# Table stores of two middle passes issued from ScalarE's queue instead of the sync engine's

**Trace summary.** The page is one execution under the profiler, slowest core; times in us unless marked ns, Lnnn a source line. Parts: engine busy times, 40 slices in busy tenths (PEclk is TensorE's granted clock), DMA queues, the critical chain, the costliest instruction groups (busy, mean ns, idle before and its releaser), DMA issues. The chain is left out here.

```text
span 10010.0 us, 146301 instructions
## 1 busy us (share of the span) xinstructions
PE 7709.4 (77%) x36512; PEld 5428.8 (54%) x36512; DVE 6209.0 (62%) x15413; ACT 1504.9 (15%) x3731; POOL 5189.2 (52%) x5339
## 2 busy tenths in 40 slices
PE   0009997888878888788878887788888858888899
PEld 0005552333333333688874474477768847777666
DVE  7989996766767777555544454457873334444454
ACT  0001113333300000000001121123330011111121
POOL 0007706666667777677767717726667710000565
PEclk9999998989989999555559968868985556666899
DMA  1018995666656566322224463346764422222465
GB/s 42 13 21 297 323 335 201 229 229 229 229 192 224 213 222 220 97 60 61 60 58 114 118 183 90 94 122 158 178 170 129 127 64 59 56 55 55 127 161 142
DMA packets 1505284, 1440.56 MB, mean 144 GB/s; under 512 B 1092401, under 2 KB 1213170, under 8 KB 1505194
## 3 DMA queue, kind: packets, MB, share of 16 engines
q1 hardware_dynamic: 807210, 1016.75, 30.7%
q10 hardware_dynamic: 527744, 231.26, 8.8%
q0 software_dynamic: 170240, 191.58, 8.4%
HBM read 505.45 MB, written 941.88 MB: 145 GB/s over the span
## 5 line engine op out<-in xcount | busy, mean ns | idle before, releaser
L2247 DVE TENSOR_TENSOR fl_y<-fl_y_ps,fl_by 128x384 f32<-128x384 f32 x2352 | 1174.2, 550 | 679.7 <-PE fl_y_ps L2240 669.2
L2240 PE MATMUL fl_y_ps<-wy,fl_xt 64*128 64x384 f32 x4704 | 1191.6, 561 | 30.3 <-ACT fl_xt L2587 29.3
L1996 POOL DMA_INDIRECT fm_far<-PT,fm_idx x448 | 434.0, 969 | 1477.9 <-DMA fm_feat<-win_feat 1348.7
L1146 POOL DMA_INDIRECT f_far<-T,f_idx x896 | 866.8, 967 | 508.8 <-issue 259.5
L2488 POOL DMA_INDIRECT fl_far<-Y,fl_idx x896 | 866.0, 967 | 492.1 <-issue 252.4
L2491 POOL DMA_INDIRECT fl_near<-Y,fl_rec x896 | 864.1, 964 | 277.1 <-issue 276.2
L2508 PE MATMUL fl_agg_ps<-fl_band_b,fl_near 128*64 128x384 f32 (+2 forms) x2240 | 668.0, 421 | 273.6 <-DMA fl_near<-Y,fl_rec 271.4
L1174 PE MATMUL f_agg_ps<-f_band_m,f_far 128*64 128x256 f32 (+2 forms) x2240 | 639.3, 423 | 255.6 <-DMA f_far<-T,f_idx 215.2
L2508 PE MATMUL fl_agg_ps<-fl_band_f,fl_far 128*64 128x256 f32 (+2 forms) x2240 | 663.9, 433 | 195.5 <-DMA fl_far<-Y,fl_idx 152.6
L2240 PEld LDWEIGHTS fl_y_ps<-wy,fl_xt 64*128 64x128 f32 x4704 | 500.1, 202 | 561.7 <-DVE fl_y L2247 255.0
L2690 PE MATMUL fl_agg_ps<-fl_far,fl_band_f 128*128 128x64 f32 x2240 | 571.6, 426 | 162.7 <-DMA fl_near<-Y,fl_rec 153.4
(11 more groups left out here) (340 smaller groups left out, 14020.0 us busy)
## 6 DMA issues: line engine op xcount, KB each, us to landing
Y<-fl_y SPq DMA_DIRECT2D x112, 4032.0 KB
Y<-y_y SPq DMA_DIRECT2D x56, 4032.0 KB
KV<-ct_qkv ACTq DMA_DIRECT2D x56, 896.0 KB
fl_dst<-win_dst SPq DMA_DIRECT2D x56, 512.0 KB
fq_dst<-win_dst SPq DMA_DIRECT2D x56, 512.0 KB
f_own<-T SPq DMA_DIRECT2D x112, 224.0 KB
f_scale<-dinv_row SPq DMA_DIRECT2D x112, 224.0 KB
UT<-f_ut ACTq DMA_DIRECT2D x56, 448.0 KB
```

What stands on the lines that cost most here:

```text
L1146: pool.indirect_dma_start(out=far[h][:, k], out_offset=None, in_=g.T0[:], in_offset=bass.IndirectOffsetOnAxis(ap=idx[h][:, 0, k:k + 1], ax ...
L2240: return nc.tensor.matmul(y_ps[u % banks][:], xt[r0:r1, bass.ts(q % BT, P)], weights[r0:r1, c * YC:(c + 1) * YC], start=True, stop=True)
L2247: return nc.vector.tensor_tensor(y[:, q, part], y_ps[u % banks][:], by[:, part], ALU.add)
```

**Old kernel.**

| what | before |
|---|---|
| median of 3 runs | 10002.9 us (10000.5 to 10012.92) |
| profiled execution | 10011.86 us, span 10010.0 us |
| granted TensorE clock, whole span | 0.8 |
| busy: PE, DVE, POOL, ACT | 77%, 62%, 52%, 15% |
| layer 0's expansion stores issued | from 1575 us, its pass's last ones by 2812 us |
| layer 1's pass | some 2830 to 4040 us |

**Reference program.**

```python
dst = jnp.concatenate([edge_index[0], edge_index[1]])
src = jnp.concatenate([edge_index[1], edge_index[0]])
grp = jnp.concatenate([edge_type, edge_type + R])          # R = 9
seg = dst * G + grp                                        # G = 18
x = emb                                                    # [50000, 64]
for l in range(3):
    xs = x[src]
    A = jax.ops.segment_sum(xs, seg, num_segments=N * G).reshape(N, G, E)
    h = jnp.einsum('nge,gef->nf', A, weights[l]) + cnt @ biases[l]
    x = jax.nn.relu(h) if l + 1 < 3 else h
```

**Modification.**

`store(n, h)` is issued by ScalarE's sequencer, not by the sync engine's. It was issued after the loads of supertile n + 2 and ahead of those of n + 3; it is now issued after the rectification of supertile n + 1, with the same wait for the expansion of supertile n. The sync engine keeps the loads and the final waits.

```diff
         @block.sync
         def _(sp):
-            def store(n, h):
-
-                sp.wait_ge(s.taken.sem, s.taken.at(NU * (n + 1))).then_inc(g.sp_gate, 1)
-                sp.dma_start(node_rows(dest, n), y[h][:]).then_inc(s.stored[h].sem, 16)
-
             def pair(i):
                 for h in range(2):
                     j = 2 * i + h
...
-                    if started(j - 2):
-                        store(j - 2, h)
             sp.dma_start(by[:], ...)
             turns(sp, NJ // 2, pair)
-            store(NJ - 2, 0)
-            store(NJ - 1, 1)
...
         def _(act):
+            def store(n, h):
+
+                act.wait_ge(s.taken.sem, s.taken.at(NU * (n + 1)))
+                act.dma_start(node_rows(dest, n), y[h][:]).then_inc(s.stored[h].sem, 16)
+
             def pair(i):
                 for h in range(2):
+                    j = 2 * i + h
                     if counting:
-                        count(2 * i + h, h, i)
-                    rectify(2 * i + h, h)
+                        count(j, h, i)
+                    rectify(j, h)
+                    if started(j - 1):
+                        store(j - 1, 1 - h)
             turns(act, NJ // 2, pair)
+            store(NJ - 1, 1)
```

**Outcome.** Change in run time: -1.7%.

| what | before | after |
|---|---|---|
| median | 10006.76 us (4 runs) | 9836.67 us (4 runs, 9828.5 to 9839.55) |
| ratio, 95% interval | 1 | 0.9829 (0.9812 to 0.9846) |
| profiled execution: time, span | 10011.86, 10010.0 us | 9828.5, 9826.0 us |
| granted TensorE clock, whole span | 0.8 | 0.808 |

What follows compares the result with a forecast made beforehand. GpSimd's gathers were taken to bound the two middle passes; four fifths of the removable 191 us wait, about 153 us, off 10003 us gave 9850 us, between 9805 and 9925 us in 8 cases of 10.

Steps and rivals of the forecast that it cites:

- Which engine paces the passes: In two middle passes, 56 supertiles each, GpSimd's gathers set the pace: sixteen gathers of a supertile in 20.04 us.
- The wait as a load standing behind the store: GpSimd's wait for the 8 KB record load, queued behind the 4,032 KB store: 232.9 us over both passes, 191.0 us removable.
- the factor of four fifths: Share of GpSimd's 191 us wait in the two middle passes expected to come back: 191 x 0.8, about 153 us.
- TensorE as the next limit: In the middle passes TensorE would be over 90% busy in a 20.04 us supertile, so not all 191 us returns.
- Gathers slowed by the store, the part said to stay: Part of TensorE's 267.6 us wait for gathered near rows comes from gathers slowed by the store, and stays.
- The way to no gain: Near rows' late landing paces TensorE; freed 191 us becomes waits for gathered rows, time near 10005 us; within 0.2%: 0.09.
- ScalarE has room for the store: ScalarE, taking over the store, is busy 474 of 1220 us in the first middle pass, 36 of 1200 in the second.

**Why the prediction was right, and which term was too small.**

**Main cause.** In the kernel before, the sync engine queued a 4,032 KB table store just ahead of the next loads, so an 8 KB record load that GpSimd needs for its next sixteen gathers was in use only some 15 us after its issue. GpSimd sets the pace of both passes and waited 191 us in all for these records. With the store in another queue this wait is 4 us, GpSimd's idle time before the gathers of the two passes fell by 174.7 us (769.2 to 594.5), the two passes got 174.6 us shorter, and the kernel went from 10006.8 to 9836.7 us. What counts is the order within a queue: with all transfers left on the sync engine's queue and only the loads put ahead of the store, the kernel took 9840.9 us; with all of them on ScalarE's queue and the store ahead, it took 10025.5 us, where the kernel before took 10024.5 us beside them.

**Which engine paces the passes: right.** The prediction took GpSimd's sixteen gathers of a supertile, 20.04 us, for the floor. The passes now take 20.3 and 20.2 us a supertile, and what is left of GpSimd's idle time, but for the openings of the passes, is the 0.30 us that stands between any two gathers.

**The wait as a load standing behind the store: right.** It was read from three rows, the store's issue, the load's issue 3 us later, and GpSimd's first gather 15 us after that. With the loads issued on their own queue, but only once the store had landed, the wait was back as well (276 us) and the kernel took 10086.5 us.

The Trainium skill, "DMA: Bandwidth & Descriptors", section "Queues, rings and completion order", says that the sync engine and ScalarE each own one row of rings on the same 16 DMA engines, that a DMA engine takes a ring's descriptors in order, and that it goes round robin between rows by the packet. These runs agree on the rows and the order: behind the store in either row the records were late (191 and 214 us of waiting), in the other row or ahead of the store they weren't (4 and 2 us). The turn by the packet itself is shown by no run here.

**The size: too small by 17 to 22 us, in the factor of four fifths.** The prediction let only four fifths of the 191 us come back, 153 us, for fear that TensorE could not keep a supertile in 20.04 us. The passes got 174.6 us shorter and the medians 170 us. Two things were off, and they partly cancel. The 191 us was too large a bound: the profile counts into each of the 79 waits the 0.30 us that stands between any two gathers, so some 24 us of it could not go and some 167 us could. And nothing was held back: all of the 167 us came back, and some 7 us more from gathers whose longer idle time (up to 2.0 us before, at most 0.8 us after) the profile puts down to GpSimd's own issue. The same count gives the two passes their shares: 140.1 us in 49 waits before makes some 125 us in layer 0, which got 125.0 us shorter; 50.8 us in 30 waits makes some 42 us in layer 1, which got 49.6 us shorter.

**TensorE as the next limit: wrong.** The prediction had TensorE over 90% busy in a supertile of 20.04 us. By its own rows that is 92% in layer 0 and 89% in layer 1. Measured it is 85% in both (896 of 1050 us, and 765 of 900 us), as TensorE's busy time a supertile in layer 0 fell from 18.4 to 17.3 us (851 us over 742 gathers before, 896 us over 829 after, 16 a supertile). Its matmuls of the two passes took 2483.6 us in all after 2523.5 us before (1177.5 + 655.5 + 650.6 and 1191.6 + 668.0 + 663.9 on the two pages), and GpSimd lost no time to TensorE.

**Gathers slowed by the store, the part said to stay: right, but it costs no time.** Before, TensorE waited 267.6 us for rows of the `near` gathers. Of this, 259.0 us fell between 1 and 15 us behind a store's issue, which is about the time that a store takes, and 1.4 us in the rest, though the rest makes up 630 of the 2114 us counted. Now it waits 202.2 us, 194.4 us of it behind a store and none in the rest. As GpSimd has no idle time beyond its 0.30 us gaps, these waits don't set the pace. The way to no gain, in which the freed time turns into such waits, didn't come about: they fell by 65 us.

**ScalarE has room for the store: right.** Its sequencer needs 0.43 us to issue one, and from 1600 to 2650 us, in layer 0, ScalarE was busy 463 of 1050 us.

**What to carry to other kernels.**

Where a small load that an engine is waiting for is issued just behind a large store of the same queue, look at the time from its issue to its first use: here 15 us for 8 KB. Put the load ahead of the store or into another queue; the two are worth the same here (0.9817 and 0.9829 of the time before), and the first needs no other engine. The gain is bounded by the pacing engine's idle time beyond its ordinary gap: a wait of the profile includes that gap, here 0.30 us in each of 79 waits, so of 191 us some 167 could come back, and did. Before taking a guessed share off such a bound, look for the next floor: here the gathers' own pace, 20.34 us a supertile with that gap, with the passes now at 20.2 to 20.3 us.

**What the runs showed of the hardware that was not expected.**

**The issue itself gets longer behind the store.** The median issue of the record load on the sync engine's queue took 1112 ns before. In the changed kernel it takes 333 ns. From the answers on the tile of the records, before and then after (duration ns min/median/max, first and last start):

```profile
L2465 SPq DMA_DIRECT2D fl_rec<-rec x112: 332/1112/1187, 1519.3 to 3983.8; - x112
```

```profile
L2460 SPq DMA_DIRECT2D fl_rec<-rec x112: 332/333/1577, 1519.5 to 3812.5; - x112
```

It goes with the store ahead in the queue and not with the engine: with everything on ScalarE's queue and the store first, ScalarE's sequencer took 1.06 and 1.16 us for the two small loads (16 and 8 KB) of the piece shown, and with everything on the sync engine's queue and the loads first, the median issue of the record load was 333 ns again. Here that cost no time; on a sequencer that also runs an engine's critical work it could.

**The granted TensorE clock was higher where TensorE was busier, in layer 0 alone.** In 1600 to 2650 us it was 0.91 with TensorE busy 851 us before, and 0.94 with 896 us after. With the loads held until the store had landed it was lower than before:

```profile
1600.00:2650.00 1050.00, 847.12 (x3726) 342.31 (x3724) 714.17 (x1685) 406.92 (x1371) 701.89 (x730) 0.88 0.65 225
```

In layer 1, from 2900 to 3800 us, it doesn't go that way: 0.93 with 744 us busy before, and 0.92 with 768 us in the kernel with the loads ahead of the store in one queue. Each of these figures is of one execution, and over the whole span the four executions of the changed kernel had a clock of 0.786 to 0.808, with times within 11.1 us of one another. So that a shorter wait on GpSimd raised the clock is not shown. The matmuls of the two passes did take 39.9 us less. As the 174.6 us are all idle time of GpSimd that went, shorter matmuls can count among them only as far as they let the loads be issued earlier; how much that was, was not separated.
